# A decoder layer on one core: other buffers and another order for the late expert tiles, and another place for the last w2 splits

### Which function is being tuned?

```python
x = x + attn(layernorm(x))                # linear attention over 512 tokens, 8 batches, D = 256
x = x + cross_attn(layernorm(x), ctx)     # 16 heads of 64, causal softmax over 512 x 512 scores
x = x + moe(layernorm(x))

def moe(h):                               # 4096 tokens, 16 experts, each token takes its top 4
    probs = softmax(h @ router_w + router_b)
    topw, topi = top_k(probs, 4)
    topw = topw / sum(topw)
    c = combine(topw, topi)               # [tokens, 16], zero where an expert isn't chosen
    out = 0
    for e in range(16):
        out += (gelu(h @ w1[e] + b1[e]) @ w2[e] + b2[e]) * c[:, e]     # 256 -> 512 -> 256
    return out
```

### What does the change do?

The late tiles (from 25 on) use three raw w1 buffers instead of four, and the load of tile j + 5 is issued in step j, behind the split of tile j + 2. The space goes to two more results buffers, which makes six from tile 18 on. There are nine tails instead of seven. `AT_END` is 3 instead of 2, so that all half tiles stand one place earlier. In the last attention pair (63), the w2 splits of experts 14 and 15 no longer stand between the steps of the softmax: 14 is split behind the last `soften`, 15 and 6 behind the transposes, 7 in the first expert steps; `even` of block 2 stands behind `soften` of block 1, and `weigh` of pair 62 between them.

```diff
@@ -36,7 +36,7 @@
...
-GROUP, AT_END = 3, 2
+GROUP, AT_END = 3, 3
@@ -49,7 +49,7 @@
...
-NY, NT, NT_AT, MORE_TAILS, Y_AT = 3, 5, 15, 2, 18
+NY, NT, NT_AT, MORE_TAILS, Y_AT, MORE_Y = 3, 5, 15, 4, 18, 3
@@ -142,6 +142,7 @@
...
+        self.bits = bits
@@ -176,7 +177,7 @@
...
-        dve.tensor_reduce(half, in_groups[:, :, GROUP - 1], AX.X, add).then_inc(done.of("half"), 1)
+        dve.tensor_reduce(half, in_groups[:, 0:N_HALVES, GROUP - 1], AX.X, add).then_inc(done.of("half"), 1)
@@ -1043,7 +1044,7 @@
...
-TURN_AT, W2_IN_PAIR = 17, {61: (2, 3), 62: (4, 5), 63: (14, 15)}
+TURN_AT, W2_IN_PAIR = 17, {61: (2, 3), 62: (4, 5)}
@@ -1070,7 +1071,7 @@
...
-            plan += [*high_w2(6), *turns, *low_w2(6), *high_w2(7), *low_w2(7), *finish, *scatters]
+            plan += [*turns, *high_w2(15), *low_w2(15), *high_w2(6), *low_w2(6), *finish, *scatters]
@@ -1104,6 +1105,11 @@
...
+        if n == B * PAIRS - 1:
+            plan += [("scores", (n, 3)), ("scores", (n, 2)), *turns[0:2], ("soften", (n, 3)), *turns[2:4], ("soften", (n, 2))]
+            plan += [("even", (n, 3)), *turns[4:], *first, ("scores", (n, 1)), ("soften", (n, 1)), ("even", (n, 2)), finish[0]]
+            plan += [*high_w2(14), ("even", (n, 1)), *second, *finish[1:], *low_w2(14), *scatters]
+            continue
@@ -1112,12 +1118,12 @@
...
-    plan += [("add_b2", (b - 1, 1)), ("store_x2", b - 1), ("split_w1", 0), ("turn_x", 0), ("load_x", 2), ("high_late", 0), ("low_late", 0),
+    plan += [("add_b2", (b - 1, 1)), ("store_x2", b - 1), ("split_w1", 0), ("turn_x", 0), ("load_x", 2), *high_w2(7), *low_w2(7), ("high_late", 0), ("low_late", 0),
...
-        steps = [("turn_x", j + 1), ("load_x", j + 3), ("turn_tables", None), ("give_tables", None), ("hidden", j), ("high_late", j + 1), *chain[:1], ("split_w1", j + 2), ("load_w1", j + 4), ("low_late", j + 1), ("results", j - 1), ("turn_hidden", j), *chain[1:]]
+        steps = [("turn_x", j + 1), ("load_x", j + 3), ("turn_tables", None), ("give_tables", None), ("hidden", j), ("high_late", j + 1), *chain[:1], ("split_w1", j + 2), *(("load_w1", t) for t in (j + 4, j + 5) if (t > MORE_AT) == (t == j + 5)), ("low_late", j + 1), ("results", j - 1), ("turn_hidden", j), *chain[1:]]
@@ -1827,7 +1833,7 @@
...
-FEW, MORE, MORE_AT = 2, 4, 25
+FEW, MORE, MORE_AT, MORE_W1 = 2, 4, 25, 3
@@ -1851,15 +1857,16 @@
...
-        w1_raw = [*(as_w1(tile) for tile in (ahead.ctx32, ahead.x1_0)), *(sb(f"w1_raw{i}", [P, KC, FF])[:] for i in (2, 3))]
+        w1_raw = [*(as_w1(tile) for tile in (ahead.ctx32, ahead.x1_0)), sb("w1_raw2", [P, KC, FF])[:]]
+        late_y = sb("late_y", [P, RT, RT, D])
...
-        in_scr = kept.scr.rearrange("p i e -> p (i e)")
-        tails = [*tail, *(of[:, 0:in_tail].rearrange("p (a c) -> p a c", a=RT) for of in (room[:, RT * D:RT * D + in_tail], in_scr))]
-        y.append(room[:, 0:RT * D].rearrange("p (a c) -> p a c", a=RT))
-        y_at = lambda j: j % NY if j < Y_AT else (j - Y_AT) % (NY + 1)
+        in_bits = kept.bits[:, 2 * P:]
+        tails = [*tail, *(of[:, 0:in_tail].rearrange("p (a c) -> p a c", a=RT) for of in (room[:, RT * D:RT * D + in_tail], *(in_bits[:, i * in_tail:(i + 1) * in_tail] for i in range(3))))]
+        y += [room[:, 0:RT * D].rearrange("p (a c) -> p a c", a=RT), late_y[:, 0], late_y[:, 1]]
+        y_at = lambda j: j % NY if j < Y_AT else (j - Y_AT) % (NY + MORE_Y)
@@ -1874,6 +1881,8 @@
...
+        w1_buffer_of = {j: j % (FEW if j < MORE_AT else MORE_W1) for j in tiles}
+        in_w1_before = {j: max((i for i in tiles[:j] if w1_buffer_of[i] == w1_buffer_of[j]), default=None) for j in tiles}
@@ -1885,7 +1894,7 @@
...
-        w1_loaded = [landed(f"w1_loaded{i}", [j for j in tiles if buffer_of[j] == i]) for i in range(MORE)]
+        w1_loaded = [landed(f"w1_loaded{i}", [j for j in tiles if w1_buffer_of[j] == i]) for i in range(MORE_W1)]
@@ -1916,14 +1925,13 @@
...
-                before = in_buffer_before[j]
+                before = in_w1_before[j]
...
-                w.wait_ge(w1_lo, j - 3 if j in THREE_AHEAD else None, j in THREE_AHEAD)
...
-                sp.dma_start(w1_raw[buffer_of[j]], d['w1'][bass.ds(own, 1)].rearrange("a (k p) n -> p (a k) n", p=P)
-                             ).then_inc(w1_loaded[buffer_of[j]].of(j), 16)
+                sp.dma_start(w1_raw[w1_buffer_of[j]], d['w1'][bass.ds(own, 1)].rearrange("a (k p) n -> p (a k) n", p=P)
+                             ).then_inc(w1_loaded[w1_buffer_of[j]].of(j), 16)
@@ -2027,6 +2035,7 @@
...
+                w.wait_ge(gone["x2_out"], B - 1, j == Y_AT + NY + 1)
@@ -2048,14 +2057,14 @@
...
-                w.wait_ge(w1_loaded[buffer_of[j]], j)
+                w.wait_ge(w1_loaded[w1_buffer_of[j]], j)
...
-                dve.tensor_copy(flat(w1[j % 2][0][:]), flat(w1_raw[buffer_of[j]])).then_inc(w1_hi.of(j), 1)
+                dve.tensor_copy(flat(w1[j % 2][0][:]), flat(w1_raw[w1_buffer_of[j]])).then_inc(w1_hi.of(j), 1)
...
-                dve.tensor_tensor(flat(w1[j % 2][1][:]), flat(w1_raw[buffer_of[j]]), f32(flat(w1[j % 2][0][:])),
+                dve.tensor_tensor(flat(w1[j % 2][1][:]), flat(w1_raw[w1_buffer_of[j]]), f32(flat(w1[j % 2][0][:])),
```

### What does the profiler show before the change?

How to read it: one execution, slowest core, us unless ns; L and a number is a source line. 1 busy time by engine, 2 the same in 40 slices (tenths; PEclk the granted TensorE clock), 3 DMA queues, 4 the chain that set the end, 5 groups by cost and what they waited for, 6 DMA issues and landing times.

```text
span 1554.2 us, 34265 instructions
## 1 busy us (share of the span) xinstructions
PE 1493.2 (96%) x11627; PEld 1250.5 (80%) x11627; DVE 1124.2 (72%) x2737; ACT 1060.0 (68%) x2711; POOL 478.4 (31%) x403
## 2 busy tenths in 40 slices
PE   5999899999999999999999999998999999899997
PEld 5999667777777777777777776776999999899997
DVE  6888576687678677777777777677988666566673
ACT  5777576676676676677667667667876676567765
POOL 3344100001301202203203103104467665546474
PEclk9999999999999999999999999999999999999999
DMA  4221780090670770860921202027777877668784
GB/s 111 82 96 55 227 223 2 19 269 9 207 231 16 226 206 23 253 171 31 280 65 54 89 2 84 16 98 227 175 170 209 208 202 185 155 155 205 174 200 55
DMA packets 163338, 212.40 MB, mean 137 GB/s; under 512 B 16560, under 2 KB 125408, under 8 KB 163168
## 3 DMA queue, kind: packets, MB, share of 16 engines
q1 hardware_dynamic: 135120, 172.51, 37.0%
q0 software_dynamic: 26736, 36.65, 12.2%
q10 hardware_dynamic: 1312, 1.05, 0.2%
HBM read 88.27 MB, written 121.90 MB: 135 GB/s over the span
## 4 chain that ended last, share of the span: by engine, by line
PE 69%; ACT 13%; DVE 11%; issue 4%; DMA 3%; POOL 1%; POOLq 0%; DVEq 0%; ACTq 0%
PE ex_Y L1987 10%; PE ex_H L1967 10%; PE xa_work L1326 7%; PE xa_S L1359 6%; PE xa_work L1407 6%; PE xa_work L1424 6%; PE xa_work L1395 6%; ACT xa_prob L1509 6%; PE xa_work L1337 5%; ACT xa_probT L1523 3%; PE a_work L578 3%; DVE xa_nmax L1636 2%; DVE xa_prob L1648 2%; PE ex_X L1943 2%; DMA out<-ex_y,ahead_bits 1%
## 5 line engine op out<-in xcount | busy, mean ns | idle before, releaser
L1509 ACT ACTIVATE xa_prob<-xa_S,xa_nmax 128x512 f32<-128x512 f32 (+3 forms) x512 | 266.3, 535 | 112.7 <-DVE xa_nmax L1636 111.9
L2106 POOL DMA_INDIRECT out<-ex_y,ahead_bits x106 | 183.5, 1732 | 134.2 <-POOLq L2102 58.6
L1987 PE MATMUL ex_Y<-experts_w_hi,ex_hT 128*128 x1144 | 216.9, 281 | 6.8 <-DVE ex_hT L2077 6.7
L1967 PE MATMUL ex_H<-ex_xT,ex_w 128*128 128x256 f32 x1536 | 200.2, 287 | 0.5 <-DVE ex_xT L2073 0.4
L1636 DVE TENSOR_REDUCE xa_nmax<-xa_S 128x2 f32<-128x1024 f32 (+3 forms) x256 | 197.7, 814 | 1.2 <-PE xa_S L1370 1.2
L1523 ACT ACTIVATE xa_probT<-xa_work 128x512 f32<-128x512 f32 x256 | 139.9, 603 | 82.0 <-PE xa_work L1395 81.5
L1821 POOL DMA_INDIRECT expert_rows<-kept_xn,kept_rows x112 | 111.4, 995 | 260.8 <-DVE xa_prob L1648 218.6
L1967 PEld LDWEIGHTS ex_H<-ex_xT,ex_w 128*128 128x128 f32 x1536 | 188.7, 192 | 1.0 <-issue 0.9
L1987 PEld LDWEIGHTS ex_Y<-experts_w_hi,ex_hT 128*128 128x128 f32 x1144 | 181.3, 189 | 8.1 <-issue 7.4
L1648 DVE TENSOR_SCALAR xa_prob<-xa_prob,xa_sums 128x512 f32<-128x512 f32 (+3 forms) x512 | 169.1, 383 | 6.8
L1395 PE MATMUL xa_work<-ahead_ident,xa_prob 128*128 128x128 f32 x1280 | 158.3, 279 | 9.1 <-DVE xa_prob L1648 8.0
(11 more groups left out here) (416 smaller groups left out, 3660.4 us busy)
## 6 DMA issues: line engine op xcount, KB each, us to landing
expert_rows<-xa_room_of_w_hi_and SPq DMA_DIRECT2D x256, 273.0 KB, 7.6
ex_w_raw<-in_w SPq DMA_DIRECT2D x27, 512.0 KB, 4.4
ahead_ctx<-in_w SPq DMA_DIRECT2D x26, 512.0 KB, 4.1
ahead_x<-in_w SPq DMA_DIRECT2D x26, 512.0 KB
kept_x<-expert_rows SPq DMA_DIRECT2D x44, 273.0 KB, 4.3
experts_w_lo<-in_w SPq DMA_DIRECT2D x6, 1024.0 KB, 5.5
kept_xn<-expert_rows SPq DMA_DIRECT2D x20, 273.0 KB, 4.1
expert_rows<-xa_room_of_w_hi_and SPq DMA_DIRECT2D x38, 136.5 KB, 5.2
```

The source lines that it names most:

```text
L1509: m = act.activation(prob[n % 2][:, odd, PROB_AT[i]:PROB_AT[i] + width], SB[slot[at]][:, odd, col:col + width], ACT.Exp, bias=nmax[n % 2][ ...
L1967: m = pe.matmul(bank[:, (f % 2) * ROWS:(f % 2 + 1) * ROWS], ww[:, c, f * P:(f + 1) * P], xx[:, c, :], start=(i == 0), stop=(i == len(terms ...
L1987: m = pe.matmul(YB[a][:, 0:D], hh[:, f, a * P:(a + 1) * P], W2[:, bass.ds(own * WE + f * D, D)], start=(i == 0), stop=(i == len(terms) - 1))
L2106: pool.indirect_dma_start(out, bass.IndirectOffsetOnAxis(tail_of(j)[:, a, 0:1].bitcast(I32), 0), y[y_at(j)][:, a, :], None, compute_op=ALU.add
```

### How fast was the old version?

| | us |
|---|---|
| median of 3 runs | 1548.91 (1548.56 to 1553.99) |
| the profiled execution, its own time | 1555.91 |
| span of the profile | 1554.2 |
| TensorE busy, all of the span | 1493.2 (96%) |
| VectorE / ScalarE / GpSimd busy | 1124.2 / 1060.0 / 478.4 |
| TensorE busy from 1060 to 1070 (10 us, end of the last attention pair) | 5.46 |
| TensorE busy from 1180 to 1284 (104 us, expert tiles) | 104.00 |
| TensorE busy from 1284 to 1357 (73 us, expert tiles) | 66.52 |
| TensorE busy from 1357 to 1535 (178 us, expert tiles) | 177.67 |
| last three DMA issues of GpSimd | start at 1542.82, 1544.66, 1546.51 |
| raw w1 load, from issue to landing | 4.4 (median) |

### What did the forecast say?

TensorE, busy 96% of the span, was taken as the bound, so only its standstills could pay. The terms gave 1548.9 - 9.0 - 2.1 = 1537.8 us, plus 0.4 for what comes back: 1538.2, range 1533.5 to 1544.0.

### Did it help?

Run time stayed within half a per cent, down by 0.27%.

| us | before | after |
|---|---|---|
| median of 20 runs | 1549.62 (1547.57 to 1556.22) | 1546.61 (1544.37 to 1552.08) |
| mean of the 20 runs | 1551.18 | 1546.96 |
| the profiled execution | 1555.91 | 1546.35 |
| span of the profile | 1554.2 | 1544.5 |

The ratio of after to before is 0.9973 (95% interval 0.9962 to 0.9983): faster by 0.3%, where 0.7% was forecast. The two profiled executions lie 9.6 us apart, the medians only 3.0 us. The 20 runs of before are the reason: 12 lie between 1547.6 and 1549.9 us and 8 between 1553.6 and 1556.2, and the profiled execution, at 1555.91 us, belongs by its time with the 8.

A forecast was written before the change was run, and what follows sets the result against it.

The forecast's parts named there:

- What bounds the kernel: Whole kernel: TensorE is busy 96% of the span, so the change can only pay where TensorE stands still.
- The mechanism of the stall: Expert tiles, around 1350 us: ScalarE waits 9.0 us for a results buffer whose add has not landed, TensorE 6.7 behind it.
- I expect the whole stall to go: Expert tiles: six results buffers let adds fall behind two tiles more, about 11 us, which covers the 9.0 us.
- The size of the stall: Expert tiles: 6.7 us of TensorE waiting plus 1.5 and 0.8 us at the lower clock, 9.0 us in all.
- The last attention pair: Attention's end: w2 subtraction moved behind the softmax, scaling run beside the exponentials; 2.1 us come off the VectorE chain.
- The 0.4 us: Last attention pair: added to the forecast because splits moved behind the transposes may give back some tenths.
- Three raw w1 buffers: Late expert tiles: three are enough, as a load is issued about three tiles ahead of its split and lands in 4.4 us.
- Three full tiles at the end: End of the expert tiles: three full tiles at the end were counted as zero.

### Why the prediction missed

The main cause of what was measured: the change shortens the end of the attention by 2.1 us on average and removes a stall of the expert tiles whose size differs from one execution to the next. The forecast took that size, 9.0 us, from a profiled execution that was 7.0 us slower than the median. In a profile of the kernel before near its median the tiles were only 4.5 us longer than in a profile of the changed kernel near its median (455.8 against 451.3 us, executions of 1550.28 and 1546.35 us). The median fell by 3.0 us (1549.62 to 1546.61, ratio 0.9973), and the mean of the same runs by 4.2 (1551.18 to 1546.96); the forecast was a fall of 10.7.

- **What bounds the kernel, right.** TensorE was said to run without a gap in the expert tiles but for one stall. In eight profiles, of the two kernels and of kernels with a part of the change, at the same work, the tiles took 450.9 to 454.6 us where TensorE waited 0.2 to 2.8 us in them, and 455.8 to 464.7 us where it waited 4.1 to 10.6.
- **The mechanism of the stall, right.** It was put down to a results buffer whose add had not landed, and six buffers were to cover it. With only the two new buffers taken back out of the changed kernel, its mean rose from 1546.3 to 1552.5 us, and ScalarE waited 12.8 us for adds in its profile. ScalarE's longest single wait for an add was 3.8 to 9.0 us in the four profiles with four buffers and 0.9 to 3.7 us in the four with six.
- **"I expect the whole stall to go", nearly right.** A second profile of the changed kernel, at 1547.91 us, still had one wait of 3.7 us for a buffer, and TensorE waited 1.9 us behind it.
- **The size of the stall, the step that failed.** The prediction took 9.0 us (6.7 of waiting and 2.3 at the lower clock) from the profiled execution of 1555.91 us and subtracted it from the median of 1548.91; the table before the prediction showed both. Subtracted from the execution that they were read in, the same terms give 1555.91 - 9.0 - 2.1 + 0.4 = 1545.2 us, 1.4 under the measured median. The two profiled executions do differ by 9.7 us of span: +1.6 at the start, -2.1 at the attention's end, -8.9 in the tiles, -0.3 in the tail. A second profile of the kernel before, at 1550.28 us, had 4.1 us of waits of TensorE in the tiles, in several short pieces, and its tiles were 4.4 us shorter than in the first. So about half of the 9.0 us was missing there, and no profile of a still shorter execution was taken. The forecast of 1538.2 also lies 5 us under the shortest run of any kernel here (1543.4).
- **The last attention pair, right on average.** 2.1 us were forecast. The last 16 transposes, which the shortened chain of VectorE releases, started 31.7 us behind the pair's projection in all three profiles of the old order, and 29.6 us in the two of the new order in which nothing else held them. The whole stretch took 46.5, 45.1 and 46.6 us in the old order (mean 46.1) and 44.5, 43.2, 44.4, 44.4 and 43.2 in the new (mean 43.9). Single pairs of executions differ by 0.6 to 3.4 us, so the gain isn't 2.1 in every one. The 0.4 us that were added for the splits moved back were not there: TensorE's idle time behind them grew from 0.81 us to 0.85 at most.
- **Three raw w1 buffers, right.** In the first profile of the changed kernel TensorE's waits in the expert tiles add up to 0.2 us, so no w1 load reached it late.
- **Three full tiles at the end, counted as zero.** With two of them instead, the mean was 1545.6 against 1546.3 us. The runs of either spread over 4 to 5 us, so zero was not refuted with six buffers. With four, everything that the tile change holds beside the buffers seems to cost 3.8 us in the mean (1552.5 us against 1548.7 with the attention's new order alone); which part does so stays open.

How the 3.0 us of the median divide between the two parts stays open as well. With the attention's new order alone the median was 2.3 us under 12 runs of the kernel before and 3.8 under 35 others; with the tile part alone it was 1.1 and 2.6 us under the same two. No comparison of medians gives the tile part 9 us.

The adds are chained on purpose, and the chain keeps GpSimd waiting: 74.0 us of its idle time from 1180 us on stand ahead of adds in the changed kernel. The Trainium skill, DMA: Bandwidth & Descriptors, section Rules for kernel authors, says that an accumulating DMA reads its destination and writes it later, that another write landing in between is lost, and to "Wait for the earlier DMA's semaphore"; no run here left the wait out, so none shows the loss.

What sets the size of the backlog in an execution stays open. The runs show only where it surfaces: at about 1350 us in one, at 1378 to 1477 in another, with the same program and the same data.

### What carries over to other kernels?

Compare the profiled execution's own time with the median before you subtract a wait from the median. If the profile is several microseconds above it, a single long wait in it is first of all a candidate for that difference: subtract it from the profiled execution's own time, and take a second profile near the median to see what the typical execution has of it. A producer that hands buffers to a serial consumer with uneven latency needs depth for the worst backlog. A single long wait costs more than several short ones of the same sum, as here about 2 us of each were absorbed on the way to TensorE.

### What did the runs show that I had not expected?

The same program on the same data has expert tiles of 455.8 us in one execution and 460.2 in another, and with only the attention changed 464.7. TensorE's waits in them, 4.1, 7.1 and 10.6 us, come behind ScalarE's waits for chained result adds to land. Single adds on the chain of waits held it for 2.4 to 7.8 us.

The end of the last attention pair has two speeds in the new order. In two profiles the granted clock from 1060 to 1070 us was 1.00 and the stretch took 43.2 us; in three it was 0.83 and the stretch took 44.4 or 44.5, as the 16 weighing matmuls took 4.0 to 4.1 us instead of 2.4. The idle time of TensorE ahead of them was 1.4 us in all five. In the old order one group ran long in each of three profiles: the weighing (3.8 us, stretch 45.1) or the last transposes (4.1 us, stretch 46.5 and 46.6). What decides which group it is, or that none is, stays open. The Trainium skill, TensorE: Matmul & The Clock Gate, section What's actually happening, names two levels, 1.2 GHz and 2.4 GHz; by the rows the same groups take up to twice as long (12 results matmuls 2.93 us against 1.42), which agrees.
